# Global maxima by one broadcast product, a rewritten softmax factor chain, and weights turned in pairs

**Trace summary.** How to read it: one execution, slowest core, us unless ns; L and a number is a source line. 1 busy time by engine, 2 the same in 40 slices (tenths; PEclk the granted TensorE clock), 3 DMA queues, 4 the chain that set the end, 5 groups by cost and what they waited for, 6 DMA issues and landing times.

```text
span 518.8 us, 9627 instructions
## 1 busy us (share of the span) xinstructions
PE 404.6 (78%) x3585; PEld 289.0 (56%) x3585; DVE 313.1 (60%) x856; ACT 238.0 (46%) x507; POOL 154.6 (30%) x192
## 2 busy tenths in 40 slices
PE   5788876868798989999978965720993247699997
PEld 4566654656687864444544953210542235589996
DVE  2989878898473511222321267769898987546633
ACT  4346554465644411222211104881596677665551
POOL 4388764698320340000000171035010001214310
PEclk9999999898888998999989987655556557999999
DMA  8941111890007022111100135000000000000002
GB/s 283 385 169 21 20 23 21 323 404 9 1 4 271 38 89 92 37 43 44 42 20 21 30 101 239 0 2 1 2 1 0 3 4 2 0 2 0 1 21 76
DMA packets 18513, 36.95 MB, mean 71 GB/s; under 512 B 2424, under 2 KB 14916, under 8 KB 17060
## 3 DMA queue, kind: packets, MB, share of 16 engines
q1 hardware_dynamic: 17540, 33.85, 18.8%
q0 software_dynamic: 928, 2.49, 1.5%
HBM read 29.19 MB, written 5.90 MB: 68 GB/s over the span
## 4 chain that ended last, share of the span: by engine, by line
PE 49%; DVE 22%; issue 13%; ACT 10%; POOL 3%; DMA 1%; SPq 1%; DVEq 0%; ACTq 0%; POOLq 0%
PE psum L1404 9%; PE psum L1406 5%; PE psum L2529 5%; PE psum L2562 3%; PE psum L1483 2%; PE psum L1444 2%; PE psum L1036 2%; PE psum L2568 2%; PE psum L908 2%; ACT experts L1845 1%; PE psum L2546 1%; DVE ring L952 1%; PE psum L1461 1%; PE psum L675 1%; DVE ring L2121 1%
## 5 line engine op out<-in xcount | busy, mean ns | idle before, releaser
L1404 PE MATMUL psum<-experts,ring 128*64 x128 | 46.4, 507 | 0.7 <-ACT ring L1553 0.7
L1405 PE MATMUL psum<-experts,ring 128*64 128x512 f32 (+1 forms) x128 | 46.4, 507 | 0.0
L1205 DVE TENSOR_TENSOR ring<-ring,psum 128x512 f32<-128x512 f32 x13 | 8.9, 688 | 57.7 <-PE psum L1405 34.5
L1353 POOL DMA_INDIRECT front<-expert_results,slot_of x10 | 9.5, 947 | 110.4 <-DMA expert_results<-ring 107.6
L1444 PE MATMUL psum<-front,shared 128*128 128x256 f32 (+1 forms) x160 | 36.3, 382 | 0.0
L1444 PEld LDWEIGHTS psum<-front,shared 128*128 128x128 f32 x160 | 30.4, 197 | 3.7
L2529 PE MATMUL psum<-experts 128*128 128x256 f32 (+1 forms) x120 | 27.5, 372 | 4.6 <-ACT experts L2592 4.6
L1406 PE MATMUL psum<-experts,ring 128*128 x80 | 29.6, 512 | 1.2 <-issue 1.2
L1404 PEld LDWEIGHTS psum<-experts,ring 128*64 128x64 f32 x128 | 16.6, 139 | 22.5 <-issue 19.0
L654 PE MATMUL psum<-experts,ring 128*128 128x256 f32 x108 | 25.1, 382 | 3.5 <-DVE experts L508 1.5
L2529 PEld LDWEIGHTS psum<-experts 128*128 128x128 f32 x120 | 21.8, 190 | 7.6 <-ACT experts L2592 5.4
(11 more groups left out here) (385 smaller groups left out, 1115.5 us busy)
## 6 DMA issues: line engine op xcount, KB each, us to landing
experts<-in_experts SPq DMA_DIRECT2D x8, 1536.0 KB, 12.7
experts<-in_x SPq DMA_DIRECT2D x9, 384.0 KB, 9.0
expert_rows<-zeros SPq DMA_DIRECT2D x1, 1664.0 KB, 14.6
ring<-expert_rows SPq DMA_DIRECT2D x26, 64.0 KB, 2.2
shared<-in_shared SPq DMA_DIRECT2D x1, 1536.0 KB, 17.7
experts<-in_ffn_q SPq DMA_DIRECT2D x1, 1536.0 KB, 6.4
experts<-in_ffn_s SPq DMA_DIRECT2D x1, 1536.0 KB, 9.7
experts<-in_pos_embed SPq DMA_DIRECT2D x1, 1152.0 KB, 9.4
```

Source lines behind the costliest of these rows:

```text
L1404: nc.tensor.matmul(out[0:HALF, :], rows[:, 0:HALF], slot_w(t, block, k, n), **flags)
L1405: return nc.tensor.matmul(out[HALF:P, :], rows[:, HALF:P], own_w(t, block, k, n), **flags)
```

**Old kernel.**

- time, median of 3 runs: 510.11 us (509.95 to 513.26)
- span of the profiled execution: 518.8 us
- PE busy: 404.6 us (78%)
- VectorE (DVE) busy: 313.1 us (60%)
- ScalarE (ACT) busy: 238.0 us (46%)
- GpSimd (POOL) busy: 154.6 us (30%)
- chain that ended last: PE 49%, DVE 22%, issue 13%, ACT 10%

**Computes.**

```python
def quant_act(x, bit):                       # one scale for the whole tensor
    n = 2 ** (bit - 1) - 1
    s = jnp.max(jnp.abs(x)) / n
    return jnp.clip(round(x / s), -n - 1, n) * s, s

w_int = clip(round(w / w_s[:, None]), -128, 127)    # w_s: one scale per row, wq wk wv wo

# int_softmax, after the integer exponential
exp_sum = jnp.sum(exp_int, axis=-1, keepdims=True)
factor = ste_floor(2.0 ** 32 / exp_sum)
exp_int = ste_floor(exp_int * factor / 2.0 ** (32 - 8 + 1))
probs, ps = quant_act(exp_int / 128, 8)      # again one maximum over everything

# around it
xq, xs = quant_act(query, 8)
q, qs = quant_act(q, 8); k, ks_ = quant_act(k, 8); v, vs = quant_act(v, 8)
aw, aws = quant_act(jnp.einsum('ntd,nsd->nts', q * scaling, k), 8)
attn, as_ = quant_act(attn, 8)
```

**Patch.** Each maximum is made by one product (for two values, two products) whose stationary operand is the candidate column, read with stride 0 as a 128x128 matrix, and whose moving operand is the identity; each partition of the result holds all 128 candidates, and VectorE reduces them. The weight matrices are turned two at a time, at the end of slots 9 and 11, and copied out in slots 10 and 12. The factor chain after the reciprocal has four operations and a reduction where it had seven and a reduction; the rounding to int16 is done on the maximum alone. The second product of exponentials and factors moves from ahead of the maximum of the probabilities to behind the first halving.

```diff
@@ -1476,7 +1476,7 @@
                 else:
                     pe.wait_ge(out_added.sem, out_added.done(NT - 1))
                 if c == MOE_EARLY:
-                    pe.wait_ge(l1_w_ready.sem, l1_w_ready.done(3))
+                    pe.wait_ge(l1_w_ready.sem, l1_w_ready.done(1))
                 for u in range(2):
                     m = min(P, MOE_CHUNKS[c][1] - u * P)
                     for k in range(KF):
@@ -1624,8 +1624,6 @@
         b_inv = sb("b_inv", [P, 6])
         b_off = sb("b_off", [P, 6])
         peak_in = sb("peak_in", [P, 3])
-        peak_row = sb("peak_row", [P, 1])
-        peak_diag = sb("peak_diag", [P, 3])
         peaks = sb("peaks", [P, 3])
         tile_peak = sb("tile_peak", [P, NT])
 
@@ -1635,28 +1633,20 @@
         l1_w_turned = signal("l1_w_turned")
         l1_w_ready = signal("l1_w_ready")
         peak_cand = signal("peak_cand")
-        peak_turned = signal("peak_turned")
-        peak_diag_ready = signal("peak_diag_ready")
         peak_spread = signal("peak_spread")
         BINS = {"x": 0, "qk": 1, "scores": 2, "probs": 3, "out": 4}
 
         def peak(dve, step, which, n):
 
-            i = BINS[which]
-            dve.wait_ge(peak_turned.sem, peak_turned.done(i))
-            nc.vector.tensor_reduce(peak_row[0:n, :], psum[0:n, 7, 0:P], AX.X, ALU.max).then_inc(step.sem, step.one())
-            dve.wait_ge(step.sem, step.sofar())
-            nc.vector.tensor_scalar(peak_diag[0:n, 0:n], ident[0:n, 0:n], peak_row[0:n, 0:1], None, ALU.mult).then_inc(peak_diag_ready.sem, 1)
-            dve.wait_ge(peak_spread.sem, peak_spread.done(i))
-            nc.vector.tensor_copy(peaks[:, 0:n], psum[:, 7, 0:n]).then_inc(step.sem, step.one())
+            dve.wait_ge(peak_spread.sem, peak_spread.done(BINS[which]))
+            nc.vector.tensor_reduce(peaks[:, 0:n], psum[:, 7, 0:n * P].rearrange("p (j c) -> p j c", j=n), AX.X, ALU.max).then_inc(step.sem, step.one())
             dve.wait_ge(step.sem, step.sofar())
 
         def peak_tensor(pe, which, n):
-            i = BINS[which]
-            pe.wait_ge(peak_cand.sem, peak_cand.done(i))
-            nc.tensor.transpose(psum[0:n, 7, 0:P], peak_in[:, 0:n], ident).then_inc(peak_turned.sem, 1)
-            pe.wait_ge(peak_diag_ready.sem, peak_diag_ready.done(i))
-            nc.tensor.matmul(psum[:, 7, 0:n], ones[0:n, :], peak_diag[0:n, 0:n], start=True, stop=True).then_inc(peak_spread.sem, 1)
+            pe.wait_ge(peak_cand.sem, peak_cand.done(BINS[which]))
+            for j in range(n):
+                mm = nc.tensor.matmul(psum[:, 7, j * P:(j + 1) * P], peak_in[:, j:j + 1].to_broadcast((P, P)), ident, start=True, stop=True)
+            mm.then_inc(peak_spread.sem, 1)
 
         def l1_sync(sp):
 
@@ -1682,25 +1672,26 @@
                     nc.vector.tensor_scalar(l1_w[:, m, :], l1_w[:, m, :], w_inv[:, m:m + 1], ROUND, ALU.mult, ALU.add).then_inc(step.sem, step.one())
                 dve.wait_ge(step.sem, step.sofar())
                 nc.vector.tensor_scalar(l1_wi[i], l1_w[:, 2 * i:2 * i + 2, :], ROUND, None, ALU.subtract).then_inc(l1_wi_ready.sem, 1)
-            if 9 <= t < 13:
-                i = t - 9
+            if t in (10, 12):
+                i = t // 2 - 5
                 dve.wait_ge(l1_w_turned.sem, l1_w_turned.done(i))
-                nc.vector.tensor_copy(l1_wT[:, :, i * D:(i + 1) * D],
-                                      psum[:, 3, :].bitcast(BF16)[:, 0:2 * D].rearrange("p (k d) -> p k d", k=KD)).then_inc(l1_w_ready.sem, 1)
+                nc.vector.tensor_copy(l1_wT[:, :, 2 * i * D:2 * (i + 1) * D].rearrange("p k (m d) -> p k m d", m=2),
+                                      psum[:, 3, :].bitcast(BF16).rearrange("p (m k d) -> p k m d", m=2, k=KD)).then_inc(l1_w_ready.sem, 1)
 
         def l1_weights_tensor(pe, t):
-            if not 8 <= t < 12:
+            if t not in (9, 11):
                 return
-            i = t - 8
-            pe.wait_ge(l1_wi_ready.sem, l1_wi_ready.done(i))
+            i = t // 2 - 4
+            pe.wait_ge(l1_wi_ready.sem, l1_wi_ready.done(2 * i + 1))
             if i == 0:
                 pe.wait_ge(sh_added.sem, sh_added.done(MOE_EARLY - 1))
             else:
                 pe.wait_ge(l1_w_ready.sem, l1_w_ready.done(i - 1))
-            bank = psum[:, 3, :].bitcast(BF16)
-            for k in range(KD):
-                for c in range(2):
-                    tr = nc.tensor.transpose(bank[:, k * D + c * P:k * D + c * P + P], l1_wi[i][:, c, k * P:(k + 1) * P], identb[:, :])
+            bank = psum[:, 3, :].bitcast(BF16).rearrange("p (m k d) -> p m k d", m=2, k=KD)
+            for m in range(2):
+                for k in range(KD):
+                    for c in range(2):
+                        tr = nc.tensor.transpose(bank[:, m, k, c * P:(c + 1) * P], l1_wi[2 * i + m][:, c, k * P:(k + 1) * P], identb[:, :])
             tr.then_inc(l1_w_turned.sem, 1)
 
 
@@ -1922,7 +1913,7 @@
         pv_v = [l1_f[:, i, :].bitcast(BF16).rearrange("p (t d) -> p t d", t=NT) for i in (1, 4)]
         l1_o = l1_f[:, 2:4, :].rearrange("p m n -> p (m n)").rearrange("p (t s x) -> p t s x", t=NT, s=POS_TILE)
         sm_max, sm_shift, sm_sum, sm_t, sm_g = [view(front, 3840 + i * NT * HEADS, NT, HEADS) for i in range(5)]
-        sm_top = view(front, 3840 + 5 * NT * HEADS, NT * HEADS // 2).bitcast(I16)
+        top = sb("top", [P, 1], I16)
         sm_const = sb("sm_const", [P, 8])
         sm_scale_ready, sm_shifted = Count("sm_scale_ready", gate_done, GROUPS), Count("sm_shifted", up_done, GROUPS)
         sm_whole, sm_power = Count("sm_whole", silu_done, GROUPS), Count("sm_power", hidden_done, GROUPS)
@@ -2033,21 +2024,15 @@
             dve.wait_ge(sm_summed.sem, sm_summed.done(NT - 1))
             nc.vector.reciprocal(sm_t[:, :, :], sm_sum[:, :, :]).then_inc(step.sem, step.one())
             dve.wait_ge(step.sem, step.sofar())
-            nc.vector.tensor_scalar(sm_sum[:, :, :], sm_t[:, :, :], 2.0 ** 32, None, ALU.mult).then_inc(step.sem, step.one())
-            dve.wait_ge(step.sem, step.sofar())
-            nc.vector.tensor_scalar(sm_t[:, :, :], sm_sum[:, :, :], ROUND, ROUND, ALU.add, ALU.subtract).then_inc(step.sem, step.one())
-            dve.wait_ge(step.sem, step.sofar())
-            nc.vector.tensor_tensor(sm_g[:, :, :], sm_t[:, :, :], sm_sum[:, :, :], ALU.is_gt).then_inc(step.sem, step.one())
-            dve.wait_ge(step.sem, step.sofar())
-            nc.vector.tensor_tensor(sm_t[:, :, :], sm_t[:, :, :], sm_g[:, :, :], ALU.subtract).then_inc(step.sem, step.one())
-            dve.wait_ge(step.sem, step.sofar())
-            nc.vector.tensor_scalar(sm_t[:, :, :], sm_t[:, :, :], 2.0 ** -24, None, ALU.mult).then_inc(step.sem, step.one())
-            dve.wait_ge(step.sem, step.sofar())
-            nc.vector.tensor_scalar(sm_sum[:, :, :], sm_t[:, :, :], 32767.0, None, ALU.mult).then_inc(step.sem, step.one())
-            dve.wait_ge(step.sem, step.sofar())
-            nc.vector.tensor_scalar(sm_top[:, :], sm_sum[:, :, :].rearrange("p t g -> p (t g)"), 0.5, None, ALU.subtract).then_inc(step.sem, step.one())
-            dve.wait_ge(step.sem, step.sofar())
-            nc.vector.tensor_reduce(peak_in[:, 0:1], sm_top[:, :], AX.X, ALU.max).then_inc(peak_cand.sem, 1)
+            nc.vector.tensor_scalar(sm_sum[:, :, :], sm_t[:, :, :], 2.0 ** 32, ROUND, ALU.mult, ALU.add).then_inc(step.sem, step.one())
+            dve.wait_ge(step.sem, step.sofar())
+            nc.vector.tensor_scalar(sm_sum[:, :, :], sm_sum[:, :, :], ROUND, 2.0 ** -24, ALU.subtract, ALU.mult).then_inc(step.sem, step.one())
+            dve.wait_ge(step.sem, step.sofar())
+            nc.vector.scalar_tensor_tensor(sm_g[:, :, :], sm_t[:, :, :], 2.0 ** 8, sm_sum[:, :, :], ALU.mult, ALU.is_lt).then_inc(step.sem, step.one())
+            dve.wait_ge(step.sem, step.sofar())
+            nc.vector.scalar_tensor_tensor(sm_t[:, :, :], sm_g[:, :, :], -2.0 ** -24, sm_sum[:, :, :], ALU.mult, ALU.add).then_inc(step.sem, step.one())
+            dve.wait_ge(step.sem, step.sofar())
+            nc.vector.tensor_reduce(peak_in[:, 0:1], sm_t[:, :, :], AX.XY, ALU.max).then_inc(peak_cand.sem, 1)
 
         def l1_softmax_pool(pool):
             pool.wait_ge(sm_root_in.sem, sm_root_in.done(0))
@@ -2121,9 +2106,10 @@
                 nc.vector.tensor_tensor(by_head(sm_x[t % 2]), by_head(sm_e[t]), over_keys(sm_t[:, t, :]), ALU.mult).then_inc(sm_product.sem, 1)
 
             product(0)
-            product(1)
             peak(dve, step, "probs", 1)
-            nc.vector.tensor_scalar(peaks[:, 1:2], peaks[:, 0:1], 0.5, -0.25, ALU.mult, ALU.add).then_inc(step.sem, step.one())
+            nc.vector.tensor_scalar(top[:, :], peaks[:, 0:1], 32767.0, -0.5, ALU.mult, ALU.add).then_inc(step.sem, step.one())
+            dve.wait_ge(step.sem, step.sofar())
+            nc.vector.tensor_scalar(peaks[:, 1:2], top[:, :], 0.5, -0.25, ALU.mult, ALU.add).then_inc(step.sem, step.one())
             dve.wait_ge(step.sem, step.sofar())
```

(2 more changed lines are left out.)

**Predicted.** The prediction took the matrix engine (PE) to bound the kernel in the expert slots. It summed 6.2 (waits, issue time, half clock) + 0.8 + 1.4 + 0.3 + 0.4 = 9.1 us less, giving 501.0 us, range 498.0 to 505.0.

**Effect.** Run time went down by 1.4%.

The kernel after took 506.13 us (median of four runs, 504.46 to 506.80), the kernel before 511.69 us beside it (four runs, 509.95 to 519.00). The ratio is 0.9864 with a 95% interval of 0.9814 to 0.9913: about 7.0 us less, between 4.5 and 9.5. Single executions of one kernel differ by up to 12 us, so later runs matter here: over the 75 runs of before that stood beside the experiments its median was 515.1 us.

What follows compares the result with a forecast made beforehand.

Steps and rivals of the forecast that it cites:

- The waits for the weight copies: PE's gaps before layer-1 weight turns in the expert slots should go: 3.4 us, plus 1.2 before the next products.
- The half clock: Four expert products behind PE's longest wait took 3.63 us where 1.98 was possible; 1.65 us should go.
- The maxima: Broadcast product and one reduction per maximum: x and output 1.4 us less together, q/k and scores 0.3 together.
- The factor chain: On VectorE, three dependent passes over 160 columns fewer and the rest merged: 0.8 us less.
- The probabilities: At their maximum, the second factor product no longer fills the wait and one scalar step is added: 0.4 us less.

Runs made afterwards that it cites:

- the repetition: The kernel after run once more with no edit, against the kernel before: 506.19 us against 513.85, ratio 0.984 (0.977 to 0.9911).

**Why the prediction was right in its cause and high in its size.**

**The waits for the weight copies: right, and the main cause.** The forecast was that PE's waits ahead of the turned weights go, with the issue time behind them: 3.4 and 1.2 us. With the pairs alone the kernel took 506.91 us against 515.23 (ratio 0.982, 0.977 to 0.987), and the whole change 506.13 against 511.69 (0.9864, 0.981 to 0.991). In the profiles the expert slots shrank from 93.8 us, in a profile of before at full clock there, to 88.1, also at full clock, by 5.8 us. Of these 4.6 are the listed waits and issue times. Most of the rest is overlap of successive products that is lost where PE stops: from the product ahead of the longest wait to the expert product behind it 2.85 us passed, where the kernel with the early copy had 0.44, and only 2.09 of the difference are listed. With single turns kept and only VectorE's copy moved to the start of its slot the kernel took 507.50 us against 515.40: it is the wait, not the number of turns. It counts in full since result stores, gathers and row sums follow the last slot: from there to the candidate for x it was 26.3 us in a profile of before and 26.2 in after, so the shift went through.

**The half clock: a term taken in full from one execution.** The forecast took 1.65 us in full, since four products behind the longest wait had run at 1.2 GHz (3.63 us in place of 1.98). Of the five profiles with that wait three had it so; they had slots of 97.2 to 97.3 us, and they were the ones in which the first products of the slots had run at about half clock as well. The other two took 1.98 us behind the same wait of 1.71 us and had slots of 93.8. Without the waits the slots still began at about half clock in four of eight profiles (89.8 to 89.9 us against 88.1 to 88.2), but no second stretch followed. So the term is worth 1.65 us in some executions (three of those five) and nothing in the others. That the pause brings it about is likely and not shown: with PE kept busy in place of waiting the products were fast in the one profile, but the kernel took 515.33 us against 515.40.

**The maxima: right.** From the end of the candidate's reduction to the first use of the maximum, x went from 1.85 to 1.21 us and the output from 1.85 to 1.22 (forecast 0.7 each); q and k from 1.56 to 1.26, the scores from 1.87 to 1.78 (forecast 0.15 each). With the maxima alone the kernel took 512.86 us against 515.23 (ratio 0.9936, 0.990 to 0.997).

**The factor chain: right. The probabilities: too high, and the loop behind them was put at nothing. This is the step that did not hold.** The forecast was 0.8 us for the chain, and from the start of the reciprocal to the candidate 2.47 us passed where it had been 3.30, 0.83 less. For the maximum of the probabilities the forecast was 0.4 us, with the second product of exponentials and factors moved behind it. The stretch from the candidate to the first product with probabilities went from 6.21 to 6.06 us, only 0.15 less. The move took the rest: with the product put back in its old place, and all else as in after, the same stretch was 5.33 us.

The forecast had no term for the loop of products with probabilities that follows. It took 18.8 and 19.1 us in two profiles of after, where it had taken 17.0 and 17.8 in two of before, so in these four the stage from the reciprocal to the output's candidate gained nothing (26.5 and 27.3 us before, 27.3 and 27.6 after). In after PE stood still three times in the middle of a tile of 64 products, for 1.41, 1.14 and 2.23 us, each time until about 1.4 us after a 16 KB packet of its own code had landed; in before two profiles showed stops of 0.41, and of 0.59 and 1.24 us. With 48 unneeded turns put on PE ahead of the loop the stops moved by exactly 48 products and the kernel took 508.28 us. That the stops are waits for code is shown.

That the shorter chain makes them longer is not shown. The kernels with the pairs or the early copy alone, whose chain and maxima are the old ones, had loops of 18.8 and 18.6 us too; the one with the new chain alone had 17.3, and the whole change with the weights turned one at a time 18.6. Among kernels without the waits the gain of the small parts was kept: the stage took 28.3 and 28.1 us with the old ones and 27.2 to 27.6 with the new. So the loop grew by 1 to 2 us beside the removal of the waits as well as beside the new small parts, and what sets the length of the stops is open.

**The sum and the level.** 9.1 us were forecast; 7.0 came by the ratio (4.5 to 9.5), and 8.2 in the repetition (0.984, 0.977 to 0.991). By stage: 5.8 us in the slots, 0.8 to 1.2 between the candidate for x and the reciprocal of the sums, 0.6 to 0.7 behind the output's candidate, nothing around the probabilities in the profiles of before and after, and the clock's share on top, of up to 1.7 us. The measured 506.13 us lies 1.1 us above the stated range. The cause is mostly the level: the range was counted down from 510.11 us, a median of three runs, and with the measured ratio that level gives 503.2 us, inside the range; the median of 75 later runs of the same kernel was 515.1. The parts measured alone add up to more than the whole (8.3 us for pairs, 2.4 for maxima and 1.7 for the chain by the medians, against 7.7), but by the intervals of their ratios each is uncertain by 2 to 2.7 us.

**What to carry to other kernels.**

When one engine fills a buffer and another empties it at the end of its own step, the filling engine waits although both have time: put the copy at the start of the step, or give it a whole step. Read such a wait with what stands behind it (issue time, handoffs), and look at whether the work that follows really hangs on it; here it did, to the last gather. And when a stage of very many tiny instructions changes its length though nothing in it was changed, look for stops in the middle of it where the program has no wait: the engine may be waiting for its code, and any instruction added or taken away ahead moves these stops. A slow stretch of the clock that one profile shows is worth its full size only if a second profile shows it too.

**What the runs showed of the hardware.**

- PE can outrun its own code. In the loop of 32x32 products (64 weight loads and 64 products a tile) it stopped, at most every second tile, for up to 2.35 us. After each of the 36 stops of over 0.12 us in the 14 profiles it went on 2.2 to 2.9 us after a 16 KB packet on the instruction queue had begun, and 1.2 to 1.6 us after that packet had ended. The Trainium skill, page "Runtime: NRT & Kernel Launch", section "Instruction fetch mechanics", says that code comes in blocks of 16 KiB (256 instructions), which the trace bears out (two tiles are 256 instructions and the stops are two tiles apart). It also says that the fetch is mostly hidden, which it was not here.
- The same wait of 1.71 us was followed by products at 1.2 GHz (3.57 to 3.65 us for four) in three executions and at 2.4 GHz (1.98 us) in two. The three had also run the first products of the slots at about half clock (granted 0.56 to 0.58), the two had not (1.00).
- Executions of one kernel differed by up to 12 us (508.4 to 520.6 us over 75 runs of before). Part of it lies ahead of the first expert product: 195.0 and 190.9 us in two profiles of before, in identical code.
